# Down projection last in a rest, second norm one rest later, and a new order of tiles in the phase of scores

**Trace summary.** One profiled execution on the slowest core, in us unless ns is written; L12 is line 12 of the kernel. 1 busy time (PEld: TensorE's weight loads), 2 busy tenths in 40 slices (PEclk: granted clock), 3 DMA queues, 4 the chain that ended last, 5 costly groups with the idle time before them and its releaser, 6 DMA issues.

```text
span 2062.6 us, 46852 instructions
## 1 busy us (share of the span) xinstructions
PE 1902.9 (92%) x18468; PEld 1463.8 (71%) x18468; DVE 1504.0 (73%) x2521; ACT 1214.7 (59%) x1999; POOL 1082.5 (52%) x2052
## 2 busy tenths in 40 slices
PE   5789999999999999999999999999999999999866
PEld 4557777777677677677777767777767767777666
DVE  5667778777777777777877777777777787777644
ACT  1656566566656656665656666655666666565632
POOL 0235555555555555555554556555555555465654
PEclk8999999999999999999999999999999999999987
DMA  6454445445444444444544544444444444453210
GB/s 205 159 184 160 138 142 168 140 147 166 137 158 152 148 150 147 158 144 142 167 136 144 169 134 155 162 138 155 152 147 150 147 159 144 142 166 127 91 58 16
DMA packets 164860, 299.29 MB, mean 145 GB/s; under 512 B 33920, under 2 KB 84864, under 8 KB 152064
## 3 DMA queue, kind: packets, MB, share of 16 engines
q1 hardware_dynamic: 164448, 295.24, 43.7%
q10 hardware_dynamic: 192, 1.05, 0.2%
HBM read 175.64 MB, written 119.54 MB: 143 GB/s over the span
## 4 chain that ended last, share of the span: by engine, by line
PE 70%; DVE 13%; ACT 12%; POOL 2%; issue 1%; DMA 1%; SPq 0%; POOLq 0%; DVEq 0%; ACTq 0%
PE pair L563 68%; ACT probs L784 8%; DVE row_max L866 7%; PE pair L566 2%; DVE staged_lo L851 2%; DVE x1t_lo L851 2%; ACT staged_hi L764 2%; ACT x1t_hi L764 1%; ACT pv_t L792 1%; DVE row_max L868 0%; DMA q_rows<-max_lo 0%; POOL h_lo L986 0%; DVE row_max L863 0%; DMA probs<-L_attn_Wqkv 0%; POOL attn_lo L999 0%
## 5 line engine op out<-in xcount | busy, mean ns | idle before, releaser
L784 ACT ACTIVATE probs<-pair 128x1024 f32<-128x1024 f32 x640 | 626.5, 1027 | 126.4 <-PE pair L563 126.1
L979 POOL TENSOR_SCALAR_AFFINE_SELECT probs<-probs 128x256 f32<-128x256 f32 (+1 forms) x896 | 371.7, 440 | 422.6 <-ACT probs L784 419.3
L986 POOL TENSOR_TENSOR h_lo<-h_fulls,h_hi 128x256 fp32r<-128x256 f32 x384 | 279.5, 739 | 306.9 <-ACT h_hi L816 306.8
L868 DVE TENSOR_REDUCE row_max<-pair 128x8 f32<-128x1024 f32 x256 | 312.5, 1221 | 110.6 <-PE pair L563 110.6
L866 DVE TENSOR_REDUCE row_max<-pair 128x2 f32<-128x1024 f32 x256 | 311.9, 1218 | 56.6 <-PE pair L563 56.6
L563 PE MATMUL pair<-k_rows,q_rows 63*128 63x512 f32 (+3 forms) x2048 | 295.0, 346 | 63.0 <-DVE staged_lo L851 28.3
L563 PE MATMUL pair<-q_rows,k_rows 64*128 64x512 f32 (+3 forms) x2048 | 316.3, 365 | 18.9 <-ACT probs L784 16.9
L563 PE MATMUL pair<-probs,v_ones 128*32 128x512 f32 (+3 forms) x4096 | 315.2, 437 | 0.9 <-ACT probs L784 0.8
L563 PEld LDWEIGHTS pair<-k_rows,q_rows 63*128 63x128 f32 x2048 | 175.4, 186 | 127.1 <-DVE row_max L866 65.5
L563 PEld LDWEIGHTS pair<-q_rows,k_rows 64*128 64x128 f32 x2048 | 164.8, 185 | 137.0 <-ACT probs L784 92.1
L808 ACT ACTIVATE h_fulls<-pair 128x256 f32<-128x256 f32 x384 | 145.0, 377 | 181.8 <-PE pair L563 179.5
(11 more groups left out here) (89 smaller groups left out, 3503.1 us busy)
## 6 DMA issues: line engine op xcount, KB each, us to landing
q_rows<-bounce SPq DMA_DIRECT2D x192, 256.0 KB
k_rows<-bounce SPq DMA_DIRECT2D x192, 256.0 KB
bounce<-staged_hi SPq DMA_DIRECT2D x128, 256.0 KB, 2.5
bounce<-staged_lo SPq DMA_DIRECT2D x128, 256.0 KB, 2.9
pv_bounce<-pv_t SPq DMA_DIRECT2D x128, 256.0 KB, 2.4
x_sb<-L_attn_x SPq DMA_DIRECT2D x32, 512.0 KB, 4.0
attn<-pv_bounce SPq DMA_DIRECT2D x64, 256.0 KB
recips<-recip_bounce SPq DMA_DIRECT2D x64, 256.0 KB
```

What stands on the lines that cost most here:

```text
L784: scalar.activation(probs[g][:, tile, :, :], pair[:, :, :], ACT.Exp, scale=scale).then_inc(s_exp, 1)
L868: vector.tensor_reduce(maxima[:, QB2_PARTS:QB0 + 1, :, p].rearrange("p b s -> p s b"), pair[:, :, :].rearrange("p s (b n) -> p s b n", n=P ...
L979: made = pool.affine_select(out=diagonal, in_=diagonal, compare_op=ALU.is_ge, fill=0.0, base=0, pattern=[[0, diagonal.shape[1]], [1, P]], ...
L986: pool.tensor_tensor(h_lo[:, m, :], h_full[(n_split_h[step] - 1) % H_BUFFERS][:, :], h_hi[:, m, :].bitcast(F32), ALU.subtract).then_inc(s_ ...
```

**Starting point.**

- time, median of 3 runs: 2069.13 us (2064.66 to 2070.85)
- the profiled execution's own time: 2064.33 us
- its span: 2062.6 us
- mean granted TensorE clock: 0.984
- PE busy: 1902.9 us (92%)
- PE weight load busy: 1463.8 us (71%)
- DVE busy: 1504.0 us (73%)
- ACT busy: 1214.7 us (59%)
- POOL busy: 1082.5 us (52%)

**Task.**

```python
qkv = x @ Wqkv                                   # x: 32 x 512 x 256
logits = einsum('bihd,bjhd->bhij', q, k) * 0.25 + slopes * (j - i)
attn = softmax(where(i >= j, logits, -inf))
x = layernorm(x + (attn @ v) @ Wout)
h = silu(x @ (w_gate / 127).T) * (x @ (w_up / 127).T)
x = layernorm(x + h @ (w_down / 127).T)
```

**Patch.** The order of tiles in the phase is another; `down` comes behind both projections at the end of the rest, and the split of its last hidden tile stays behind gate and up; the statistics and norm of the second layer norm, which stood right behind the residual, are queued and issued in the next rest (early in a rest with part 1, behind gate and up in a rest with part 0), their store in the phase after that. One wait is added to norm2, so that its small buffers aren't overwritten.

```diff
-ATTENTION = ((S, 0), (F, 0), (S, 1), (F, 1), (S, 2), (F, 2), (V, -2, 1, 0), (S, 3), (F, 3), (F, 4), (S, 4), (V, -2, 1, 1),
-             (F, 5), (S, 5), (F, 6), (S, 6), (F, 7), (V, -1, 0, 0), (V, -1, 0, 1), (S, 7), (F, 8), (S, 8), (F, 9), (S, 9))
+ATTENTION = ((S, 0), (F, 0), (S, 1), (F, 1), (V, -2, 1, 0), (F, 2), (S, 2), (F, 3), (V, -2, 1, 1), (S, 3), (F, 4), (S, 4),
+             (F, 5), (S, 5), (F, 6), (S, 6), (F, 7), (V, -1, 0, 0), (F, 8), (S, 7), (V, -1, 0, 1), (S, 8), (F, 9), (S, 9))
...
+    def second_norms(self):
+        for b, part in self.stats_due:
+            self.add("stats2", b, part)
+            self.add("norm2", b, part)
+            self.norms_due.append(("store_out", b, part))
+        self.stats_due = []
...
     def down(self, b, part):
-        self.add("split_h", b, part, 5)
         self.take("down", b, part)
         self.add("residual2", b, part)
-        self.add("norm2", b, part)
+        self.stats_due.append((b, part))
...
             self.add("send_recip", w - 2)
+        if part == 1:
+            self.second_norms()
...
             self.gate_up(ffn, part, range(4, 6))
+            self.add("split_h", ffn, part, 5)
+        if part == 0 or not has_ffn:
+            self.second_norms()
...
             self.add("stats1", k - 2, 2)
+        self.project(w + 2, 1)
         if has_ffn:
             self.down(ffn, part)
-            self.norms_due.append(("store_out", ffn, part))
         if has_out:
             self.add("norm1", k - 2, 0)
             self.norms_due.append(("norm1", k - 2, 2))
-        self.project(w + 2, 1)
...
                     vector.scalar_tensor_tensor(result[part][:, :, :], bank.rearrange("p (t d) -> p t d", t=2), W_SCALE,
                                                 x1[b % 2][:, t0:t0 + 2, :], ALU.mult, ALU.add).then_inc(s_residual2, 1)
-                    e.wait_ge(s_residual2, n_residual2[step])
+
+                elif kind == "stats2":
+                    b, part = key
+                    e.wait_ge(s_residual2, n_residual2["residual2", b, part])
...
                     e.wait_ge(s_moments2, n)
+                    if n > 1:
+                        e.wait_ge(s_norm2, 2 * (n - 1))
```

More of the change, by code:

```diff
@@ L90, in __init__ @@
         self.batches, self.units = batches, 2 * batches
-        self.order, self.norms_due = [], []
+        self.order, self.norms_due, self.stats_due = [], [], []
         self.banks, self.before = {}, {}
@@ L934, in _ @@
                     made.then_inc(s_stats2, 1)
-                    e.wait_ge(s_stats2, n_residual2[step])
+                    e.wait_ge(s_stats2, n_residual2["residual2", b, part])
                     for t in range(2):
```

**Forecast.** TensorE was taken to bound the kernel, busy 1902.9 of 2062.6 us. The seam's 28 us and some 30 us inside the phase made 58; less 11 for new waits, 47 off 2069 gave 2022 us, range 2000 to 2052.

**Effect.** The kernel now needs 3.1% less time.

Measured: 2002.91 us median (2002.58 to 2006.8, 4 runs) against 2069.99 us (2064.66 to 2070.89, 4 runs) for the kernel before. The ratio is 0.9685, 95% interval 0.9665 to 0.9706, so 67 us are gained.

What follows compares the result with a forecast made beforehand.

Steps and rivals of the forecast that it cites:

- TensorE bounds the kernel: Whole kernel: TensorE busy 1902.9 of 2062.6 us; no arithmetic removed, so only its idle time can be won or grow.
- The four waits: TensorE's steady-phase waits: 28.3 us last projection's copy, 25.2 row maxima, 17.7 exponentials, 13.5 transposed input's low half; together 84.7.
- The seam: From rest to next scores: with down last only VectorE's residual stands there; nearly all of 28 us back.
- 0.7 was said: At the seam: row maxima start about one copy, 0.7 us, earlier in each of 64 phases.
- the move of the statistics: At the seam: the second norm's statistics go to the middle of a rest; no separate size given.
- Inside the phase: Splitting weighted sums and moving the other pair forward returns about half the row-maxima and exponential waits: (25.2 + 17.7) / 2.
- x1t_lo: Inside the phase: exponentials pile up ahead of the transposed input's copies; most of its wait returns, 0.7 x 13.5 us.
- 11 us taken off for new waits: Phase and rest: later third score tile, one score pair held longer, statistics and norm between silu steps and before h_lo.

**Why the time fell by 67 us, and where the prediction was off.**

The main cause is the order of short work on VectorE and GpSimd where TensorE needs them, not any work saved: TensorE's idle time fell from 159.7 to 104.2 us, 55.5 of the 61.5 us between the profiled spans. At the seam, where a rest of the pipeline ends and the next phase of scores begins, the down projection now comes last. Then only one VectorE instruction of 0.69 us (the residual) stands between TensorE's last matmul of a rest and the row maxima, provided that the statistics of the second norm are deferred. With the new order of tiles and down last, but statistics and norm left right behind the residual, the kernel took 2069.99 us, against 2066.54 us for the kernel before timed beside it; deferring them as well gave 2002.91. The parts (idle and busy are TensorE's, over the profiled span; the kernel before has 159.7 and 1902.9 us):

| | us | change | idle | busy |
|---|---|---|---|---|
| new order of tiles, on the kernel before | 2045.57 | -21 | 138.8 | 1906.3 |
| the same, on down last | 2069.99 from 2094.63 | -25 | 149.3 | 1919.5 |
| the same, on down last and norm deferred | 2002.91 from 2025.53 | -23 | 104.2 | 1896.9 |
| down last, on the kernel before | 2094.63 | +28 | 182.6 | 1910.1 |
| norm deferred, last hidden split ahead of it, on the kernel before | 2056.0 | -11 | 146.3 | 1909.0 |
| down last, on norm so deferred | 2025.53 from 2056.0 | -31 | 119.7 | 1905.3 |

The order of tiles simply adds, 21 to 25 us in the three places where it was tried. Down last loses 28 us or gains 31, by what follows it on VectorE. The busy time is not the same in all these kernels, though each has the same 18468 matmuls: it differs by up to 22.6 us. So the waits show where a move acts, and not all of what it is worth; what makes the busy time differ outside the drain stays open.

Point by point.

TensorE bounds the kernel and only its idle time can be won: right in the main. Idle time gave 55.5 us and busy time 6.0 us. The four waits that the prediction took for those of the steady phases (84.7 us) were read over the whole span; in the steady phases they are 75.4 us.

The seam, nearly all of the 28 us back that TensorE waited for the low half of the last projection's copy (staged_lo): right. The wait for staged_lo fell from 28.3 to 3.1 us. The maxima come 0.5 us earlier in the seam (in one phase of each kernel 0.74 us behind the start of the residual, where they were 1.23 us behind the start of ScalarE's copy), where 0.7 was said. But that needs both moves together; with down last alone, the statistics left in place, it turned into waits for the row maxima of 77.3 us, 25.2 before. The prediction named the move of the statistics, but gave it no price; it was the condition for the whole gain.

Inside the phase, half of the waits for row maxima and exponentials back, 21 us, by splitting the undivided weighted sums and moving the other pair of sums forward: the size is right, a little low, and the place is in part wrong. The waits fell from 42.9 to 17.5 us, 25 us. With the order changed alone the exponentials' wait was already 2.3 us and row_max's 15.6. But the exponentials' wait was not behind the undivided sums, late in the phase: 15.8 of its 17.7 us stood ahead of scores tiles of 256 columns, in the phases read ahead of the fifth of ten, and it is gone in the new order, where the other pair of sums stands ahead of that tile. The idle time behind the undivided sums hardly changed, on ScalarE 1.96 to 1.88 us and on VectorE 1.51 to 1.34 us. What splitting them is worth no run shows.

The low half of the transposed input of gate and up (x1t_lo), 9 us back: wrong. That wait went from 13.5 to 15.2 us. I had read ScalarE's pile of exponentials ahead of the high half's copy as an effect of its 1.96 us of idle time before its copy of the weighted sums. That idle time was only divided, 1.44 and 0.44 us. And the pile was not what counts: the high half's copy starts 1.14 us behind the end of the last scores tile in one phase of each kernel, and the exponentials of that tile alone take about 1.03 us. So an earlier start of the others could give back some 0.1 us of a wait of 0.3 us (an estimate from these numbers).

11 us taken off for new waits, such as for the low half of a hidden tile (h_lo), made on GpSimd: wrong. That wait rose by 1.3 us, and no new one is among TensorE's largest. The danger was real, but the change avoids it: it splits the last hidden tile before the deferred norm. With the norm deferred alone and this split left behind it, h_lo's waits were 20.4 us and the kernel took 2085.79 us; with the split put ahead again, 2.1 us and 2056.0 us.

Left out: the drain, the last stretch, in which no new unit starts. It fell from 122.0 to 105.6 us. The first norm, which TensorE's transposes wait for, no longer queues on GpSimd behind the second norm (waits of 16.7 against 6.4 us), and TensorE was busy 3.9 us less there, at a higher granted clock (0.89 against 0.84). Deferring the norm does this: with it alone, the last hidden split ahead, the drain was 109.1 us, with down last alone 121.8 and with the order of tiles alone 121.0. The prediction counted the steady phases only and gave the drain no term. It is the largest miss.

In sum: 47 us were forecast. The drain adds 16, the missing new waits 10, the phase 4; x1t_lo takes 11 off and the seam 3. That makes 63, beside 61.5 us between the profiled spans and 67 us between the medians. (The terms of the prediction, added without rounding, make 59 rather than 58 us before the 11 are taken off.) The two false terms, x1t_lo and the new waits, are some 11 us each and of opposite sign: they cancelled, and that is luck.

**What to carry to other kernels.**

When engines take their work in a fixed order, price a move by what stands directly in front of the consumer on each engine afterwards: taking one copy out of a seam is worth nothing if 1 us of statistics slides into its place. Defer work whose result nobody waits for, and put what the next matmuls wait for ahead of it in the same queue. Read the drain of a pipeline as a stretch of its own: an order whose waits don't show while other tiles fill the gaps cost 10 us of waits there. And compare TensorE's busy time between kernels as well as its waits: with the same matmuls it moved by up to 22.6 us here.

**What the runs showed that I had not expected.**

Moving one matmul group behind another, with not one instruction added, made the kernel 28 us slower; moved with the statistics deferred, the same group made it 31 us faster. And in the drain shorter idle stretches on TensorE came with a second gain: beside 12.9 us of waits, 3.9 us less busy time for the same 627 matmuls, at a higher granted clock. That the one brought the other is read from the traces and not shown by a run of its own.
